# Folding pairs of weight tensors onto alternating partitions, with the last two blocks summed and multiplied as units of 64 rows

## The chip, the cores and the metric

One core of one Trainium2 chip runs the whole program. The metric is the device time of one execution in microseconds. The kernel before takes 394.47 us (median of 3 runs, 394.11 to 395.14).

## The reference

The kernel is one linear layer whose weight is put together at run time, added to its own input. N is 32, IN and OUT are 1024, and x holds 32 x 64 = 2048 tokens of 1024 numbers.

```python
dW = jnp.einsum('i,ijk->jk', scale * wscale, wq.astype(f32)) + jnp.dot(scale, wzp.astype(f32))
W  = weight + dW                      # 1024 x 1024; wq is 32 x 1024 x 1024 int32
db = jnp.einsum('i,ij->j', scale * bscale, bq.astype(f32)) + jnp.dot(scale, bzp.astype(f32))
return x + jnp.einsum('bsi,oi->bso', x, W) + bias + db
```

All arithmetic is in fp32. wq alone is 134 MB (32 tensors of 4.2 MB), x and the output are 8.4 MB each and weight is 4.2 MB.

## The kernel before, in words

**Staging.** x is loaded once into y (16 token tiles per partition), turned by PE against an identity and copied by ACT into xT, which stays. The output is later written over y, and stored from it. The residual is inside the weight: POOL adds an identity to the loaded weight at its diagonal (L194), so that the product yields x W' + x.

**Units.** The 1024 rows of the weight are 8 blocks of 128. Blocks 0 to 3 are taken as two units of 256 rows, with two neighbouring rows in one partition (2048 numbers a partition). Blocks 4 to 7 are units of one block, 1024 numbers a partition. The last block is cut again into two pieces along IN, of 512 numbers a partition. For each unit DVE runs over all 32 tensors: one SCALAR_TENSOR_TENSOR multiplies the integers of a tensor by its coefficient and adds them to the running sum. In the paired units (sum_paired, L219) each step waits for the step before it. In the single ones (sum_single, L236 to L245) even tensors add to W and odd ones to odd, so that a step waits only for the one before the last, and a TENSOR_TENSOR joins the two at the end.

**The ring.** SP issues the wq loads (L168) into a ring of 5 slots of 1 MB each; a slot is loaded again when DVE has used it. All loads are on SP's queue, in order. After the last of them SP waits for finished blocks and issues the stores: blocks 0 to 3 (rows of 2 KB), blocks 4 to 6 (rows of 1.5 KB), and the last block in four quarters (rows of 512 B, L179). The weight itself is loaded through ACT's queue, two units ahead (L337).

**From sum to output.** PE turns the block against the identity (turn_w, L286), ACT adds the zero point on the way to WT (L363). For each of four groups of 512 tokens (one bank of acc each) PE runs 8 matmuls of 128x512 (L318), ACT adds the bias on the way to yT (L379), PE turns it back (turn_back, L293) and ACT copies it into y (L384); for the last block DVE does this copy (L256). PE and ACT follow an order written out by hand: while a unit's product runs, DVE sums the next.

The end of the kernel runs so: last slot landed, last steps of the second piece, TENSOR_TENSOR, turn_w of four tiles, ACT, the second half of the last block's product (4 matmuls for each of the first bank, and so on), ACT, turn_back, DVE, and the last quarter's store.

Of the kernel before, what the change touches and what calls it, by code (L numbers as in the profile page):

```python
# [5 lines left out]
ALU = mybir.AluOpType  # L6
# [5 lines left out]
P = 128  # L12
BANK = 512
RING = 5
X_TILE = 4
PAIRED = 2


def cond_linear_residual(nc: bass.Bass, x, scale, wq, wscale, bq, bscale, zp, weight, bias, out):
# [8 lines left out]
    assert Q == 4 and N % 4 == 0 and TT % X_TILE == 0 and NB > 2 * PAIRED + 2  # L28


    units = [(u * 2 * P, 2) for u in range(PAIRED)] + [(b * P, 1) for b in range(2 * PAIRED, NB)]
    LAST = len(units) - 1

    blocks = [(u, j) for u, (_, r) in enumerate(units) for j in range(r)]

    pieces = [(u, 0, IN) for u in range(LAST)] + [(LAST, 0, IN // 2), (LAST, IN // 2, IN // 2)]

    turns = [(g, n) for g, (u, _, _) in enumerate(pieces) for n, (v, _) in enumerate(blocks) if u == v]

    def per_tile(g):  # L40
        u, _, kc = pieces[g]
        return SLOT // (units[u][1] * kc)


    tiles = [(g, i0, per_tile(g)) for g in range(len(pieces)) for i0 in range(0, N, per_tile(g))]

    def alternates(g):

        return units[pieces[g][0]][1] == 1


    piece_begun, piece_whole, tile_used = [], [], []
    steps = 0
    for g in range(len(pieces)):
        piece_begun.append(steps)
        for h, _, ni in tiles:
            if h == g:
                steps += ni
                tile_used.append(steps)
        steps += alternates(g)  # L60
        piece_whole.append(steps)
# [5 lines left out]
    with ctx:  # L67
# [9 lines left out]
        odd = sb("odd", [P, IN])  # L77
# [3 lines left out]
        ident = sb("ident", [P, P])  # L81
        scale_all = sb("scale_all", [P, N])
        wscale_all = sb("wscale_all", [P, N])
        zp_all = sb("zp_all", [P, N], I32)
        coef = sb("coef", [P, N])
        zp_terms = sb("zp_terms", [P, N])
# [5 lines left out]
        b_col = sb("b_col", [P, NB])  # L92
# [6 lines left out]
        weight_loaded = [sem(f"weight_loaded{s}") for s in range(2)]  # L99
# [3 lines left out]
        ident_zeroed = sem("ident_zeroed")  # L103
        ident_ready = sem("ident_ready")
        resid_added = sem("resid_added")
        setup = sem("setup")
        b_rows_ready = sem("b_rows_ready")
# [20 lines left out]
        def row_block(u, j, width):  # L128

            row0, r = units[u]  # L130
            return slice(row0 + j, row0 + (P - 1) * r + j + 1, r)

        def y_bank(q, n):
            u, j = blocks[n]
            return y[:, q * QT:(q + 1) * QT, row_block(u, j, OUT)]

        def as_bank(q):
            return acc[:, q, :].rearrange("p (t o) -> p t o", o=P)

        def tile_view(t):  # L140

            g, _, ni = tiles[t]
            u, _, kc = pieces[g]
            return ring[:, t % RING, 0:ni * units[u][1] * kc].rearrange("p (i k) -> p i k", i=ni)

        def w_part(g):
            u, k0, kc = pieces[g]
            return W[:, u % 2, k0:k0 + units[u][1] * kc]

        def unit_rows(rows, u):  # L150
            row0, r = units[u]
            return rows[row0:row0 + r * P, :].rearrange("(p r) k -> p (r k)", r=r)

        @block.sync
        def _(sp):
            for i in range(TT // X_TILE):
                sp.dma_start(y[:, i * X_TILE:(i + 1) * X_TILE, :], x_rows[:, i * X_TILE:(i + 1) * X_TILE, :]  # L157
                             ).then_inc(x_loaded[i], 16)
            for t, (g, i0, ni) in enumerate(tiles):
                u, k0, kc = pieces[g]  # L160
                row0, r = units[u]
                if t >= RING:
                    sp.wait_ge(summed, tile_used[t - RING])
                if r == 1:
                    src = wq[i0:i0 + ni, row0:row0 + P, k0:k0 + kc].rearrange("i p k -> p i k")
                else:
                    src = wq[i0:i0 + ni, row0:row0 + r * P, :].rearrange("i (p r) k -> p i (r k)", r=r)
                sp.dma_start(tile_view(t), src).then_inc(tile_loaded[t % RING], 16)  # L168

            def store(n0, n1):  # L170

                sp.wait_ge(banks_free, n1 * Q)
                sp.dma_start(out_rows[:, :, n0 * P:n1 * P], y[:, :, n0 * P:n1 * P]).then_inc(stored, 16)

            store(0, 2 * PAIRED)
            store(2 * PAIRED, NB - 1)
            for q in range(Q):
                sp.wait_ge(banks_free, (NB - 1) * Q + q + 1)
                sp.dma_start(out_rows[:, q * QT:(q + 1) * QT, (NB - 1) * P:], y_bank(q, NB - 1)).then_inc(stored, 16)  # L179
            sp.wait_ge(stored, 16 * (2 + Q))  # L180

        @block.gpsimd
        def _(pool):
            nc.gpsimd.memset(ident[:, :], 0.0).then_inc(ident_zeroed, 1)
            pool.wait_ge(ident_zeroed, 1)
            nc.gpsimd.affine_select(out=ident[:, :], in_=ident[:, :], compare_op=ALU.not_equal, fill=1.0,
                                    base=0, pattern=[[-1, P]], channel_multiplier=1).then_inc(ident_ready, 1)
            pool.wait_ge(ident_ready, 1)
            for u, (row0, r) in enumerate(units):
                pool.wait_ge(weight_loaded[u % 2], 16 * (u // 2 + 1))  # L190
                for j in range(r):
                    cols = row_block(u, j, IN)
                    diag = W[:, u % 2, j * IN + cols.start:j * IN + cols.stop:r]
                    nc.gpsimd.tensor_tensor(diag, diag, ident[:, :], ALU.add).then_inc(resid_added, 1)  # L194

        @block.vector
        def _(dve):
            dve.wait_ge(coefs_loaded, 3 * 16)
            nc.vector.tensor_tensor(coef[:, :], scale_all[:, :], wscale_all[:, :], ALU.mult).then_inc(setup, 1)  # L199
            nc.vector.tensor_tensor(zp_terms[:, :], scale_all[:, :], zp_all[:, :], ALU.mult).then_inc(setup, 1)  # L200
            dve.wait_ge(setup, 2)
            nc.vector.reduce_sum(zp_sum[:, :], zp_terms[:, :], axis=AX.X).then_inc(setup, 1)

# [3 lines left out]
            dve.wait_ge(setup, 4)  # L207
# [3 lines left out]
            def sum_paired(g):  # L211

                step = piece_begun[g]
                for t, (h, i0, _) in enumerate(tiles):
                    if h != g:
                        continue
                    dve.wait_ge(tile_loaded[t % RING], 16 * (t // RING + 1))
                    dve.wait_ge(summed, step)
                    nc.vector.scalar_tensor_tensor(  # L219
                        out=w_part(g), in0=tile_view(t)[:, 0, :], scalar=coef[:, i0:i0 + 1], in1=w_part(g),  # L220
                        op0=ALU.mult, op1=ALU.add).then_inc(summed, 1)
                    step += 1

            def sum_single(g):

                kc = pieces[g][2]
                step = piece_begun[g]
                for t, (h, i0, ni) in enumerate(tiles):
                    if h != g:
                        continue  # L230
                    dve.wait_ge(tile_loaded[t % RING], 16 * (t // RING + 1))
                    for i in range(i0, i0 + ni):
                        ints = tile_view(t)[:, i - i0, :]
                        dve.wait_ge(summed, max(step - 1, piece_begun[g]))  # L234
                        if i == 1:
                            nc.vector.tensor_scalar(odd[:, 0:kc], ints, coef[:, i:i + 1], None,  # L236
                                                    ALU.mult).then_inc(summed, 1)
                        else:
                            to = odd[:, 0:kc] if i % 2 else w_part(g)
                            nc.vector.scalar_tensor_tensor(  # L240
                                out=to, in0=ints, scalar=coef[:, i:i + 1], in1=to,
                                op0=ALU.mult, op1=ALU.add).then_inc(summed, 1)
                        step += 1
                dve.wait_ge(summed, step)
                nc.vector.tensor_tensor(w_part(g), w_part(g), odd[:, 0:kc], ALU.add).then_inc(summed, 1)  # L245

            for g, (u, _, _) in enumerate(pieces):
                dve.wait_ge(resid_added, sum(r for _, r in units[:u + 1]))
                if alternates(g):
                    sum_single(g)  # L250
                else:
                    sum_paired(g)

            for q in range(Q):
                dve.wait_ge(y_turned, (NB - 1) * Q + q + 1)
                nc.vector.tensor_copy(y_bank(q, NB - 1), as_bank(q)).then_inc(banks_free, 1)  # L256

        @block.tensor
        def _(pe):
# [12 lines left out]
            for n, (u, j) in enumerate(blocks):  # L272
                mm = nc.tensor.matmul(acc[:, 0, n:n + 1], b_rows[:, row_block(u, j, OUT)], b_coef[:, :],
                                      start=True, stop=True)
            mm.then_inc(b_done, 1)
            pe.wait_ge(xT_ready, TT)

            def turn_w(m):
                g, n = turns[m]
                u, k0, kc = pieces[g]  # L280
                j = blocks[n][1]
                pe.wait_ge(summed, piece_whole[g])
                if m >= 2:
# [146 lines left out]
```

## Time and profile before

| | |
|---|---|
| median of 3 runs | 394.47 us |
| profiled execution, its own time | 395.76 us |
| its span | 394.0 us |
| bytes moved by DMA | 155.52 MB, mean 395 GB/s |
| DVE busy | 319.4 us (81%) |
| PE busy | 269.8 us (68%) |
| ACT busy | 62.8 us (16%) |
| POOL busy | 8.0 us (2%) |

All times in the views are counted from the start of the span. The profiled execution was 1.3 us longer than the median run, and 1.8 us of its time lie outside its span. Busy shares are means over stages with different limits, so the stages have to be read one by one.

### The profile page before, as it was taken

The page shows a single profiled execution, that of the slowest core. Times are in us where ns is not written, and L with a number is a line of the kernel's source. Part 1 is how long each engine was busy: PE and PEld are TensorE (multiplying, and loading weights), DVE is VectorE, ACT ScalarE, POOL GpSimd, SP SyncE. Part 2 cuts the span into 40 slices and gives each one's busy share as a digit, 9 for nine tenths or more (in the row PEclk, how much of TensorE's full clock was granted, in tenths as well). Part 3 has the DMA queues.
Part 4 walks back from the last instruction along what each step waited for, and adds up shares of the span by engine and source line. Part 5 has one row for each costly group of instructions (what it writes and reads, how often), then busy time and mean ns, then how long its engine had stood idle before and what let it go on. Part 6 is the DMA issues. An engine that isn't in the chain of part 4 may idle for free.

```text
span 394.0 us, 2368 instructions
## 1 busy us (share of the span) xinstructions
PE 269.8 (68%) x848; PEld 139.2 (35%) x848; DVE 319.4 (81%) x239; ACT 62.8 (16%) x87; POOL 8.0 (2%) x14
## 2 busy tenths in 40 slices
PE   0991000000049999990299999999999959999796
PEld 0871000000034444440254444444454434444343
DVE  0014999999998999999989999999999999798602
ACT  1680000000011112110031121121121111111011
POOL 0002000000001000000000000000001000000000
PEclk9995555555559999996599999999999999999999
DMA  7999999999999999999999999999999999999993
GB/s 261 427 390 420 422 422 421 423 422 421 422 423 418 423 421 422 422 423 421 410 407 408 409 410 409 408 409 410 410 409 410 409 391 353 330 372 325 401 374 104
DMA packets 39037, 155.52 MB, mean 395 GB/s; under 512 B 2897, under 2 KB 6993, under 8 KB 30066
## 3 DMA queue, kind: packets, MB, share of 16 engines
q1 hardware_dynamic: 37536, 151.00, 96.3%
q10 hardware_dynamic: 1490, 4.38, 2.9%
q8 instruction: 6, 0.10, 0.1%
q14 instruction: 5, 0.04, 0.0%
HBM read 146.99 MB, written 8.39 MB: 394 GB/s over the span
## 4 chain that ended last, share of the span: by engine, by line
DMA 71%; DVE 22%; PE 5%; SPq 1%; issue 1%; ACT 0%; DVEq 0%; ACTq 0%
DMA ring<-_itok_Bx4096x_dram 71%; DVE W L219 11%; DVE W L240 5%; PE acc L318 4%; DVE odd L240 4%; DVE W L245 1%; DVE odd L236 1%; SPq L157 0%; PE acc L293 0%; SPq L168 0%; ACT yT L379 0%; ACT WT L363 0%; DVE y L256 0%; PE turn L286 0%; DVEq L234 0%
## 5 line engine op out<-in xcount | busy, mean ns | idle before, releaser
L318 PE MATMUL acc<-xT,WT 128*128 128x512 f32 x512 | 227.0, 599 | 3.3 <-ACT WT L363 3.3
L219 DVE SCALAR_TENSOR_TENSOR W<-ring,coef,W 128x2048 f32<-128x2048 int32 x64 | 150.5, 2351 | 16.0 <-POOL W L194 5.8
L318 PEld LDWEIGHTS acc<-xT,WT 128*128 128x128 f32 x512 | 96.5, 193 | 116.5 <-issue 112.1
L240 DVE SCALAR_TENSOR_TENSOR W<-ring,coef,W 128x1024 f32<-128x1024 int32 (+1 forms) x80 | 85.6, 1070 | 11.8 <-DMA ring<-_itok_Bx4096x_dram 8.8
L286 PE MATMUL turn<-ident,W 128*128 128x128 f32 x64 | 11.7, 350 | 105.3 <-DVE W L219 100.3
L240 DVE SCALAR_TENSOR_TENSOR odd<-ring,coef,odd 128x1024 f32<-128x1024 int32 (+1 forms) x75 | 79.8, 1064 | 0.0
L379 ACT ACTIVATE yT<-acc,b_col 128x512 f32<-128x512 f32 x32 | 22.0, 687 | 186.7 <-PE acc L318 186.7
L286 PEld LDWEIGHTS turn<-ident,W 128*128 128x128 f32 x64 | 10.1, 184 | 106.7 <-issue 83.2
L363 ACT ACTIVATE WT<-turn,zp_sum 128x1024 f32<-128x1024 f32 (+1 forms) x9 | 9.2, 1019 | 126.0 <-PE turn L286 126.0
L267 PE MATMUL turn<-ident,y 128*128 128x128 f32 x128 | 18.0, 299 | 11.0 <-DMA y<-in_x_dram 10.2
L293 PEld LDWEIGHTS acc<-ident,yT 128*128 128x128 f32 x128 | 15.8, 142 | 14.6 <-issue 12.7
L267 PEld LDWEIGHTS turn<-ident,y 128*128 128x128 f32 x128 | 15.7, 154 | 13.1 <-issue 10.6
L293 PE MATMUL acc<-ident,yT 128*128 128x128 f32 x128 | 19.6, 276 | 1.1 <-ACT yT L379 1.1
L352 ACT COPY xT<-turn 128x1024 f32<-128x1024 f32 x16 | 15.8, 1013 | 6.5 <-PE turn L267 6.3
L256 DVE COPY y<-acc 128x512 f32<-128x512 f32 x4 | 2.8, 691 | 17.4 <-PE acc L293 17.4
L384 ACT COPY y<-acc 128x512 f32<-128x512 f32 x28 | 16.4, 608 | 0.4 <-PE acc L293 0.4
L199 DVE TENSOR_TENSOR coef<-scale_all,wscale_all 128x32 f32<-128x32 f32 x1 | 0.2, 191 | 19.9 <-DMA zp_all<-in__lenS_dram 19.9
L194 POOL TENSOR_TENSOR W<-W,ident 128x128 f32<-128x128 f32 x8 | 7.3, 920 | 290.4 <-DMA W<-in_L_cond_weight_dram 290.4
L205 DVE MEMSET b_coef<- 1x1 f32 x1 | 0.1, 59 | 6.5 <-DMA WT<-in_L_cond_bias_dram 6.5
L245 DVE TENSOR_TENSOR W<-W,odd 128x1024 f32<-128x1024 f32 (+1 forms) x5 | 5.1, 1011 | 0.2
L236 DVE TENSOR_SCALAR odd<-ring,coef 128x1024 f32<-128x1024 int32 (+1 forms) x5 | 3.2, 639 | 0.0
L352 ACT ACT_TABLE_LOAD x1 | 1.3, 1283 | 6.5 <-issue 6.5
(13 smaller groups left out, 6.3 us busy)
## 6 DMA issues: line engine op xcount, KB each, us to landing
ring<-_itok_Bx4096x_dram SPq DMA_DIRECT2D x128, 1024.0 KB, 10.3
y<-in_x_dram SPq DMA_DIRECT2D x4, 2048.0 KB, 15.8
out_dram<-y SPq DMA_DIRECT2D x1, 4096.0 KB, 22.3
out_dram<-y SPq DMA_DIRECT2D x1, 3072.0 KB, 27.1
W<-in_L_cond_weight_dram ACTq DMA_DIRECT2D x2, 1024.0 KB, 29.5
W<-in_L_cond_weight_dram ACTq DMA_DIRECT2D x4, 512.0 KB, 7.7
out_dram<-y SPq DMA_DIRECT2D x4, 256.0 KB, 2.3
WT<-in_itok_Bx_dram ACTq DMA_DIRECT2D x1, 128.0 KB
```

Source lines behind the costliest of these rows:

```text
L194: nc.gpsimd.tensor_tensor(diag, diag, ident[:, :], ALU.add).then_inc(resid_added, 1)
L219: nc.vector.scalar_tensor_tensor(out=w_part(g), in0=tile_view(t)[:, 0, :], scalar=coef[:, i0:i0 + 1], in1=w_part(g), op0=ALU.mult, op1=ALU ...
L240: nc.vector.scalar_tensor_tensor(out=to, in0=ints, scalar=coef[:, i:i + 1], in1=to, op0=ALU.mult, op1=ALU.add).then_inc(summed, 1)
L245: nc.vector.tensor_tensor(w_part(g), w_part(g), odd[:, 0:kc], ALU.add).then_inc(summed, 1)
L267: mm = nc.tensor.transpose(turn[:, t % 2, k * P:(k + 1) * P], y[:, t, k * P:(k + 1) * P], ident[:, :])
L286: mm = nc.tensor.transpose(turn[:, m % 2, k * P:(k + 1) * P], W[:, u % 2, j * IN + k * P:j * IN + (k + 1) * P], ident[:, :])
L293: mm = nc.tensor.transpose(acc[:, q, t * P:(t + 1) * P], yT[:, q % 2, t * P:(t + 1) * P], ident[:, :])
L318: mm = nc.tensor.matmul(acc[:, q, :], WT[:, m % 2, k, :], xT[:, k, q * BANK:(q + 1) * BANK], start=(k == 0), stop=(k == KT - 1))
L352: nc.scalar.copy(xT[:, :, t * P:(t + 1) * P], turn[:, t % 2, :].rearrange("k (j p) -> k j p", p=P)).then_inc(xT_ready, 1)
L363: nc.scalar.activation(WT[:, m % 2, k0 // P:(k0 + kc) // P, :], turn[:, m % 2, k0:k0 + kc].rearrange("k (j p) -> k j p", p=P), ACT.Identit ...
L379: nc.scalar.activation(yT[:, q % 2, :], acc[:, q, :], ACT.Identity, bias=b_col[:, n:n + 1]).then_inc(yT_ready, 1)
L384: nc.scalar.copy(y_bank(q, n), as_bank(q)).then_inc(banks_free, 1)
```

## The change

**Folding.** Tensor i and tensor i + 16 are loaded side by side: of each pair of partitions the even one holds tensor i and the odd one tensor i + 16 of the same rows. A step of DVE therefore takes two tensors at once, with a column coef2 whose even partitions hold the coefficient of i and whose odd ones that of i + 16. A unit has 16 steps instead of 32. Each slot is filled by two DMAs of 64 partitions each (every second partition) instead of one DMA of 128. PE adds the two halves while it turns the block: it multiplies by fold, a 128x64 matrix with a one for both partitions of a pair.

**Units.** Blocks 0 to 5 are whole units: 128 rows, two neighbouring rows in one pair of partitions, 2048 numbers a partition, 16 chained steps. Blocks 6 and 7 are four units of 64 rows: 1024 numbers a partition, two tensors to a slot, steps that alternate between two running sums up to the 14th; then the TENSOR_TENSOR, and the last two steps one after the other. The last two slots of the last unit hold one tensor pair each.

**Weight.** It is loaded by SP, in the middle of its own loads, into a separate tile stage whose odd partitions are zero; the first step of a unit reads it from there. POOL adds the diagonal in two parts of 64 columns a block. Only the first block's weight goes through ACT's queue, ahead of the bias loads.

**Product of a 64-row unit.** WT has 64 columns. For each k PE runs two matmuls of 128x512 with the same 64 weight columns: one writes partitions 0 to 63 of a bank with one group of 512 tokens, the other partitions 64 to 127 with the next group. A unit has two banks instead of four, 16 transposes back are 8, and ACT's copies halve too. For the last unit the turning and ACT's part are cut in two by k.

**Stores.** Blocks 0 to 6 leave in one store (rows of 3.5 KB); the last block in two halves (rows of 512 B).

```diff
-PAIRED = 2
...
+    units = [(n * P, P) for n in range(WHOLE)] + [(n * P + h * H, H) for n in range(WHOLE, NB) for h in range(2)]
...
+                for a in range(2):
+                    if whole(u):
+                        to = ring[a:P:2, t % RING, :]
+                        src = wq[i + a * HALF, row0:row0 + rows, :].rearrange("(p r) k -> p (r k)", r=2)
+                    else:
+                        to = ring[a:P:2, t % RING, 0:ni * IN].rearrange("p (i k) -> p i k", k=IN)
+                        src = wq[i + a * HALF:i + a * HALF + ni, row0:row0 + rows, :].rearrange("i p k -> p i k")
+                    sp.dma_start(to, src).then_inc(tile_loaded[t % RING], 16)
...
+                load_tile(t)
+                if i == 8 and (u < WHOLE or u == WHOLE + 1):
+
+                    sp.wait_ge(summed, unit_begun[u] + 1)
+                    load_stage(u + 1 if u < WHOLE else NB - 1)
...
+            sp.wait_ge(banks_free, banks_before(LAST - 1))
+            sp.dma_start(out_rows[:, :, 0:(NB - 1) * P], y[:, :, 0:(NB - 1) * P]).then_inc(stored, 16)
+            for b in range(PAIRS):
+                sp.wait_ge(banks_free, banks_before(LAST) + b + 1)
+                sp.dma_start(out_rows[:, 2 * b * QT:2 * (b + 1) * QT, (NB - 1) * P:],
+                             y[:, 2 * b * QT:2 * (b + 1) * QT, (NB - 1) * P:]).then_inc(stored, 16)
...
+            nc.vector.tensor_scalar(coef2[:, :], coef[:, 0:HALF], half[:, 0:1], None, ALU.mult).then_inc(setup, 1)
...
+                    nc.vector.scalar_tensor_tensor(
+                        out=part, in0=ring[:, t % RING, :], scalar=coef2[:, i:i + 1],
+                        in1=part if i else stage[:, :], op0=ALU.mult, op1=ALU.add).then_inc(summed, 1)
...
+                    for i in range(i0, i0 + ni):
+                        if i == HALF - 2:
+                            dve.wait_ge(summed, step)
+                            nc.vector.tensor_tensor(part, part, odd, ALU.add).then_inc(summed, 1)
+                            step += 1
+                        paired = i < HALF - 2
...
+                        for j in range(2):
+                            at = k * P + j * H
+                            mm = nc.tensor.matmul(turn[:, u % 2, at:at + H],
+                                                  W[:, u % 2, j * IN + k * P:j * IN + (k + 1) * P], fold[:, :],
+                                                  start=True, stop=True)
...
+                    for k in range(KT):
+                        for h in range(2):
+                            at = (2 * b + h) * BANK
+                            if u == LAST and b == 0 and k == KT // 2:
+                                pe.wait_ge(WT_ready, LAST + 2)
+                            mm = nc.tensor.matmul(acc[h * H:(h + 1) * H, bank(u, b), :], WT[:, u % 2, k, 0:H],
+                                                  xT[:, k, at:at + BANK], start=(k == 0), stop=(k == KT - 1))
+                    mm.then_inc(bank_done, 1)
+                    if b:
+                        turn_back(u, b - 1)
+                turn_back(u, PAIRS - 1)
+                if u < LAST:
+                    turn_w(u + 1)
```

## Rows read from the trace of the kernel before

**Rows 1.** The page's slices: PE's granted clock and the bytes moved.

```profile
PEclk9995555555559999996599999999999999999999
...
GB/s 261 427 390 420 422 422 421 423 422 421 422 423 418 423 421 422 422 423 421 410 407 408 409 410 409 408 409 410 410 409 410 409 391 353 330 372 325 401 374 104
```

**Rows 2.** By stage: length, PE, PEld, DVE, ACT, POOL busy; clock, DMA share, GB/s.

```profile
122.00:194.00 72.00, 55.02 (x149) 25.49 (x147) 67.18 (x29) 8.76 (x14) 1.66 (x1) 0.91 1.01 421
...
194.70:238.30 43.60, 43.26 (x124) 22.07 (x124) 40.37 (x33) 8.90 (x13) 0.45 (x1) 0.96 1.03 409
238.30:280.70 42.40, 41.63 (x120) 19.87 (x119) 40.11 (x33) 7.10 (x11) 1.22 (x1) 1.00 1.03 409
280.70:323.00 42.30, 38.12 (x113) 18.31 (x111) 40.01 (x33) 7.63 (x12) 1.53 (x1) 1.00 1.03 406
323.00:347.00 24.00, 23.23 (x69) 11.42 (x70) 21.89 (x33) 4.33 (x7) 0.00 (x0) 1.00 1.00 351
...
371.00:384.60 13.60, 12.70 (x32) 6.00 (x33) 0.76 (x2) 2.06 (x3) 0.00 (x0) 0.87 1.00 376
```

**Rows 3.** The page's DMA issues: count, size, median us from issue to landing.

```profile
ring<-_itok_Bx4096x_dram SPq DMA_DIRECT2D x128, 1024.0 KB, 10.3
...
out_dram<-y SPq DMA_DIRECT2D x4, 256.0 KB, 2.3
```

**Rows 4.** Timeline of DVE: start us, length us, line, operation, idle before.

```profile
33.75 4.80 DVE L219 SCALAR_TENSOR_TENSOR W<-ring,coef,W 128x2048 f32<-128x2048 int32 x2 [5.79 <-POOL W L194]
...
101.78 22.02 DVE L219 SCALAR_TENSOR_TENSOR W<-ring,coef,W 128x2048 f32<-128x2048 int32 x9 [0.53 <-DMA ring<-_itok_Bx4096x_dram]
...
316.59 1.28 DVE L240 SCALAR_TENSOR_TENSOR W<-ring,coef,W 128x1024 f32<-128x1024 int32 x1
...
317.79 1.28 DVE L240 SCALAR_TENSOR_TENSOR odd<-ring,coef,odd 128x1024 f32<-128x1024 int32 x1
...
321.67 1.23 DVE L245 TENSOR_TENSOR W<-W,odd 128x1024 f32<-128x1024 f32 x1
...
323.03 0.75 DVE L240 SCALAR_TENSOR_TENSOR W<-ring,coef,W 128x512 f32<-128x512 int32 x1
```

**Rows 5.** Groups of instructions by shape: count, busy us, mean ns, idle before.

```profile
L318 PE MATMUL acc<-xT,WT 128*128 128x512 f32 x512 | 227.0, 599 | 3.3 <-ACT WT L363 3.3
...
L318 PEld LDWEIGHTS acc<-xT,WT 128*128 128x128 f32 x512 | 96.5, 193 | 116.5 <-issue 112.1 <-ACT WT L363 4.5
...
L379 ACT ACTIVATE yT<-acc,b_col 128x512 f32<-128x512 f32 x32 | 22.0, 687 | 186.7 <-PE acc L318 186.7
...
L363 ACT ACTIVATE WT<-turn,zp_sum 128x1024 f32<-128x1024 f32 x7 | 7.8, 1114 | 110.5 <-PE turn L286 110.5
...
L236 DVE TENSOR_SCALAR odd<-ring,coef 128x1024 f32<-128x1024 int32 x3 | 2.2, 746 | 0.0
```

**Rows 6.** Timeline of the end, from the last landed slot.

```profile
367.61 0.75 DVE L240 SCALAR_TENSOR_TENSOR W<-ring,coef,W 128x512 f32<-128x512 int32 x1 [0.30 <-DMA ring<-_itok_Bx4096x_dram]
...
371.12 0.66 PE L286 MATMUL turn<-ident,W 128*128 128x128 f32 x4 [1.61 <-DVE W L245]
...
385.40 3.60 PE L318 MATMUL acc<-xT,WT 128*128 128x512 f32 x8
...
390.53 0.69 DVE L256 COPY y<-acc 128x512 f32<-128x512 f32 x1 [0.37 <-PE acc L293]
```

**Rows 7.** Short stretches of the end, columns as in the stages.

```profile
373.00:376.00 3.00, 3.00 (x5) 1.12 (x5) 0.00 (x0) 0.00 (x0) 0.00 (x0) 0.54 1.05 407
...
384.00:386.00 2.00, 2.00 (x9) 1.12 (x8) 0.40 (x1) 0.69 (x1) 0.00 (x0) 1.00 0.42 136
...
392.00:394.00 2.00, 0.00 (x0) 0.00 (x0) 0.00 (x0) 0.00 (x0) 0.00 (x0) 0.70 0.49 138
```

**Rows 8.** Line 168, SP's issue of a ring load: ns min/median/max, first and last start.

```profile
L168 SPq DMA_DIRECT2D ring<-_itok_Bx4096x_dram x128: 327/367/652, 2.8 to 355.2; - x128
```

**Rows 9.** Line 219 alone: ns min/median/max, first and last start.

```profile
L219 DVE SCALAR_TENSOR_TENSOR W<-ring,coef,W x64: 2350/2351/2353, 33.7 to 192.1; 128x2048 f32<-128x2048 int32 x64
```

More of the change, by code:

```diff
@@ L81, in cond_linear_residual @@
         ident = sb("ident", [P, P])
+        pick = sb("pick", [P, 2, H])
+        fold = sb("fold", [P, H])
+        half = sb("half", [P, 2])
         scale_all = sb("scale_all", [P, N])
@@ L146, in w_part, with y_bank @@
[L146 to L152, printed above, removed]
+        def y_bank(u, b):
+            row0, rows = units[u]
+            if whole(u):
+                return y[:, b * QT:(b + 1) * QT, row0:row0 + rows]
+            return y[:, 2 * b * QT:2 * (b + 1) * QT, row0:row0 + rows].rearrange("p (h t) o -> p t h o", h=2)
@@ L154, in _, with load_tile @@
         @block.sync
         def _(sp):
+            def load_tile(t):
+                u, i, ni = tiles[t]
+                row0, rows = units[u]
+                for a in range(2):
+                    if whole(u):
+                        to = ring[a:P:2, t % RING, :]
[4 more added lines that the diff above has]
+                    sp.dma_start(to, src).then_inc(tile_loaded[t % RING], 16)
@@ L158, in _ @@
                              ).then_inc(x_loaded[i], 16)
[L159 to L161 removed]
+            for t, (u, i, _) in enumerate(tiles):
                 if t >= RING:
                     sp.wait_ge(summed, tile_used[t - RING])
[L164 to L180, printed above, removed]
+                load_tile(t)
@@ L216, in sum_paired, with landed, sum_whole @@
+            def landed(t):
+                dve.wait_ge(tile_loaded[t % RING], 32 * (t // RING + 1))
+            def sum_whole(u):
+                part = W[:, u % 2, :]
+                step = unit_begun[u]
+                dve.wait_ge(resid_added, 2 * (u + 1))
+                if u >= 2:
+                    dve.wait_ge(w_turned, u - 1)
+                for t, (v, i, _) in enumerate(tiles):
+                    if v != u:
                         continue
-                    dve.wait_ge(tile_loaded[t % RING], 16 * (t // RING + 1))
+                    landed(t)
@@ L271, in _ @@
             pe.wait_ge(b_rows_ready, 2)
-            for n, (u, j) in enumerate(blocks):
-                mm = nc.tensor.matmul(acc[:, 0, n:n + 1], b_rows[:, row_block(u, j, OUT)], b_coef[:, :],
-                                      start=True, stop=True)
+            for u, (row0, rows) in enumerate(units):
+                for p0 in range(0, P, rows):
+                    mm = nc.tensor.matmul(acc[p0:p0 + rows, 0, u:u + 1], b_rows[:, row0:row0 + rows], b_coef[:, :],
+                                          start=True, stop=True)
@@ L275, in _ @@
             mm.then_inc(b_done, 1)
             pe.wait_ge(xT_ready, TT)
[L278 to L283, printed above, removed]
-                    pe.wait_ge(WT_ready, m - 1)
-                for k in range(k0 // P, (k0 + kc) // P):
-                    mm = nc.tensor.transpose(turn[:, m % 2, k * P:(k + 1) * P],
-                                             W[:, u % 2, j * IN + k * P:j * IN + (k + 1) * P], ident[:, :])
+            pe.wait_ge(setup, 1)
@@ new lines, in turn_w @@
+            def turn_w(u):
+                pe.wait_ge(summed, unit_whole[u])
+                if u >= 2:
+                    pe.wait_ge(WT_ready, u - 1)
+                for k in range(KT):
+                    if whole(u):
+                        for j in range(2):
+                            at = k * P + j * H
+                            mm = nc.tensor.matmul(turn[:, u % 2, at:at + H],
+                                                  W[:, u % 2, j * IN + k * P:j * IN + (k + 1) * P], fold[:, :],
+                                                  start=True, stop=True)
+                    else:
+                        at = k * H if u < LAST or k < KT // 2 else BANK + (k - KT // 2) * H
+                        mm = nc.tensor.matmul(turn[:, u % 2, at:at + H],
+                                              half_sum(u, 0)[:, k * P:(k + 1) * P], fold[:, :], start=True, stop=True)
+                    if u == LAST and k == KT // 2 - 1:
+                        mm.then_inc(w_turned, 1)
@@ L328, in _ @@
+            turn_w(0)
+            pe.wait_ge(b_taken, 1)
+            for u in range(len(units)):
+                pe.wait_ge(WT_ready, u + 1)
+                if whole(u):
+                    product_whole(u)
+                else:
+                    product_half(u)
         @block.scalar
@@ new lines, in take_w @@
+            def take_w(u):
+                if u == LAST:
+                    n = KT // 2
+                    for i in range(2):
+                        act.wait_ge(w_turned, LAST + 1 + i)
+                        nc.scalar.activation(WT[:, u % 2, i * n:(i + 1) * n, 0:H],
+                                             turn[:, u % 2, i * BANK:i * BANK + n * H].rearrange("k (j c) -> k j c", c=H),
+                                             ACT.Identity, bias=zp_sum[:, 0:1]).then_inc(WT_ready, 1)
+                    return
+                act.wait_ge(w_turned, u + 1)
+                if whole(u):
+                    turned = turn[:, u % 2, :].rearrange("k (j r c) -> k j c r", r=2, c=H)
+                    to = WT[:, u % 2, :, :].rearrange("k j (c r) -> k j c r", r=2)
+                else:
+                    turned = turn[:, u % 2, 0:KT * H].rearrange("k (j c) -> k j c", c=H)
+                    to = WT[:, u % 2, :, 0:H]
+                nc.scalar.activation(to, turned, ACT.Identity, bias=zp_sum[:, 0:1]).then_inc(WT_ready, 1)
@@ new lines, in _ @@
+            for u in range(LAST + 1):
+                take_product(u, 0)
+                take_product(u, 1)
+                if whole(u):
+                    take_result(u, 0)
+                    take_product(u, 2)
+                    take_result(u, 1)
+                    take_product(u, 3)
+                    take_w(u + 1)
+                    take_result(u, 2)
+                    take_result(u, 3)
+                elif u < LAST:
+                    take_result(u, 0)
+                    take_result(u, 1)
+                    take_w(u + 1)
```

269 lines of the change are left out of this document (124 added, 145 removed).

## The prediction

> **What bounds the kernel now.** I read the slices of the page first, then the stages, then DVE's and PE's rows, then the end. The slices show bytes moving at 407 to 427 GB/s from the second slice to the thirty-second, with one dip to 390, and then 391, 353, 330, 372, 325 [rows 1]. By stage the DMA share stays at 1.0, and the rate follows the length of the pieces: 421 GB/s where a partition gets 8 KB at once, 406 to 409 where it gets 4 KB, 351 where it gets 2 KB [rows 2]. A slot lands 10.3 us after its issue with five of them open [rows 3], 2.5 us apart, so a fixed latency is hidden. DVE is close behind but not the bound: nine steps of 2048 run in 22.02 us, 2.45 each, where DMA needs 1.049 MB / 421 = 2.49; steps of 1024 that alternate between two sums start 1.20 apart, 2.40 a slot, where DMA needs 2.57 [rows 4]. PE works 55 of 72 us in the paired stage [rows 2], with matmuls of 599 ns in the mean over both levels of its clock [rows 5]. So up to the last slot this is a kernel of 134 MB through the ring, and the time follows the rate.
>
> After the last slot lands at 367.61 [rows 6] two things run side by side. The stores: 376 GB/s to 384.6 [rows 2]. And PE's way: last step, join, turn, 16 + 8 + 8 matmuls and the turnings back, the last quarter's copy at 390.53 [rows 6]. PE's way ends last; from 384 on DMA is less than half used [rows 7].
>
> **The change part by part, against the span of 394.0.**
>
> (a) Start, 0. The weight loaded up front falls from 2.1 to 0.5 MB, the rest comes one block at a time; when block 4 begins both kernels have loaded the same bytes (x, 64 slots, five ahead, five blocks of weight). Before, the first step began at 33.75 behind POOL [rows 4]. Now the first weight goes ahead of the bias loads and DVE waits for these instead; an earlier start by 2 us is my estimate, and it buys nothing. DMA would run dry only after x, five slots and that weight (14.2 MB), at about 38 us by the first slices [rows 1]; the first slot is free by 36. If the bias loads came 3 us later than before, that would cost 1 us or so.
>
> (b) Blocks 0 to 3, 0. Steps of 2048 before and after, pieces of 8 KB before and after. Block 4 begins its sum at 194.7 in both.
>
> (c) Blocks 4 and 5, -3.8. Before 43.6 + 42.4 = 86.0 us [rows 2]. Now they have pieces of 8 KB: 16.78 MB and 0.52 MB of weight a block at 421 GB/s, 41.1 each, 82.2. DVE needs 16 x 2.45 = 39.2 of each 41.1.
>
> (d) Blocks 6 and 7, -6.3. Before 42.3 us [rows 2] and 323.0 to 371.1, together 90.4. Now four units of 64 rows with pieces of 4 KB: 34.1 MB at 408 GB/s, 83.5 us. DVE for one unit: 1.20, 0.67 for the TENSOR_SCALAR (746 ns long [rows 5]), twelve steps of 1.20, the join, which takes 1.36 to the next start [rows 4], and two chained steps of 1.33: 20.4, four times 81.6. These are near each other, and each unit ends with three chained instructions, so I add 0.5 us: 84.0. The last sum ends at 194.7 + 82.2 + 84.0 = 360.9 instead of 371.1.
>
> (e) After the last sum, -3.4 (22.9 becomes 19.6). The last slot lands one step earlier, at 359.6. Before, 3.4 us at 409 and 13.6 at 376 GB/s followed the last landing, 6.5 MB [rows 2]; some of the 7.3 MB of stores had gone while the last slots were still landing. With rows of 3.5 KB I take the 407 GB/s of the undisturbed stretch [rows 7]: 16.0 us, to 375.6. The last block, 1.05 MB in rows of 512 B, is behind them: 136 GB/s at a share of 0.42 and 138 at 0.49 [rows 7] make about 300 at full share, 3.5 us, to 379.1; 1.0 for the completion (a lone quarter of 0.26 MB takes 2.3 from its issue [rows 3], of which 0.9 are bytes) and 0.4 to the end of the span: 380.5.
> PE's way, beside it: half the turn 0.67 [rows 6]; ACT on 256 numbers 0.47 (687 ns for 512, 1114 for 1024 [rows 5]); 16 pairs of matmuls, where eight single ones take 3.60 [rows 6], 0.43 each and 0.17 for the last one's way out. PE idles some 9 us before, so it starts at the lower clock, as it did before (0.54 of full clock between 373 and 376 [rows 7]): four pairs at 0.86, twelve at 0.43, 8.6. Then ACT 0.69, turning back 0.67, DVE 0.69, gaps 0.4: the last store is issued at 360.9 + 12.2 = 373.1 and alone would land at 375.4. The DMA queue ends 4.3 us later, so the queue is now what ends last, and the gain on PE's way is mostly under it.
>
> Edits that cost nothing: SP's second issue a slot (0.37 us [rows 8], 0.74 of 2.49; wait if an issue took over 1.2); PE's turn by fold, 16 matmuls of 64 columns, at most 16 x 0.35 = 5.6 us a block beside 27.5 of product and 2.4 of turning back, within 41.1; POOL's additions, which never stretched a step of DVE (2350 to 2353 ns over 64 [rows 9]); the stage loads in SP's queue, whose wait for the unit's first step is over by then (slot 8 waits for step 3 anyway). DVE's new waits for w_turned ask for turnings a unit or more old: unit 7 needs block 5's, done about 279, 18 us ahead. If PE fell a whole block behind, that would be the first stall.
>
> Sum: -3.8 - 6.3 - 3.4 = -13.5: span 380.5, the profiled execution's own time 395.76 - 13.5 = 382.3, and, since it was 1.3 above the median of the runs, **381.0 us**.
>
> **What no row shows.** A transfer to every second partition. From below the nearest row is the slowest loads, 351 GB/s [rows 2]: 134.2 MB would take 382 us instead of 321, +61. From above nothing is saved. I take 421 and 408, since the pieces are as long as in those rows and two halves are always open together. Two matmuls on halves of the columns: from below 0.43 a pair, from above 0.86, as in single file. I take 0.43: the weight load is half as wide (193 ns for 128 columns [rows 5]) and lies beside the matmul before it.
>
> **What the skill says to it.** The Trainium skill, DMA: Bandwidth & Descriptors, Rules for kernel authors, advises 128 partitions and at least 1 MiB a DMA, and says that two transfers to disjoint halves serialise; that speaks against the two DMAs of 0.5 MB. By the Trainium skill, SBUF — State Buffer, Door 1, a transfer's rate goes by how many ports its partitions reach, and every second of 128 still reaches all, so these halves are not the bad ones. The rule on size would be rival B below. The Trainium skill, TensorE: Matmul & The Clock Gate, Part 3, reports three column tiles at 2.38 times one, and that weight loads overlap running matmuls only in another row group, which two column halves don't have; by 2.38 of 3 a pair would take some 0.54 (an estimate), 1.8 us more on PE's way and none in the sum.
>
> **The rivals.**
> A: the column halves don't overlap, or their weight loads lie open (2 x 0.19 a pair): 32 matmuls in file, four at 0.86, 28 at 0.43, 15.5 instead of 8.6. The last store is issued at 380.0, lands at 382.3, span 382.7 or, with gaps and a later clock, 384: median 383.5. For it: the two share their rows and the moving side. Against: different outputs and weights.
> B: the transfers of half the size move at the lower of the two rates throughout: 103.8 MB of whole blocks at 408 instead of 421, +7.9: 389. DVE's margin of 5% would grow. For it: twice as many DMAs with half the bytes; against: ten open at once.
> C, the other side: the 64-partition loads lose more, because the DMA engines get in each other's way at the partitions they write. The ring's loads take 321 us, so the point from which it decides is 13.5 / 321 = 4.2% of rate, 403 GB/s in place of 421. At 10% the time is 381 + 32 = 413. For it: DMA share is 1.0 all along, nothing could hide it. Against: only that pieces and total bytes are unchanged.
> D: the change does what it says, but DVE's chained ends and the new waits put it ahead of DMA: 2 us a half unit, +8, 389; counted with B.
>
> **How the numbers follow.** Forecast 0.47, A 0.22, B with D 0.14, C 0.14, better than 378 0.03 (every load 3 GB/s faster). The range 378 to 391 takes in the first three, 0.83; C beyond is left out. The forecast's own range is 379 to 383. Within 0.3% (1.2 us, what a measurement tells from no change) lies a strip between B and C, 0.04; slower 0.13, nearly all C; faster 0.83.
>
> **What would show it.** Blocks 4 and 5: 41 us each between first steps, 421 GB/s. Four units at 21 us. DVE idle before steps on DMA. The last sum near 361. In the last product pairs of matmuls that start together, 0.43 apart once the clock is up. The last landing some 20 us after the last slot, DMA share 1.0 up to the last 2 us. It is wrong if the whole blocks run under 415 GB/s (B, C), if the matmuls of a pair start 0.43 apart (A), or if DVE has no idle time in the half units (D).

## The result and the profile after

The kernel after takes 393.47 us (median of 14 runs, 391.77 to 394.97), the kernel before, run beside it, 396.14 us (14 runs). The ratio is 0.9939, with a 95% interval from 0.9918 to 0.996: 0.6% faster. Forecast were 381.0 us and a range from 378 to 391, so the direction came true and the size did not. The span fell from 394.0 to 391.7 us, 2.3 instead of the 13.5 of the sum.

The page's slices of the kernel after, which answer to [rows 1]:

```profile
PE   0983000689979997999799988999799999999994
...
PEclk9998555579986999599959996899779999999999
DMA  7999999999999999999999999999999999999913
GB/s 261 421 393 420 422 422 421 422 422 418 424 418 425 418 422 422 421 422 420 421 422 422 422 420 423 419 421 417 409 410 410 410 409 410 410 408 417 419 68 107
```

The rate now stays at 408 to 425 GB/s from the fourth slice to the thirty-eighth; the sag at the end of [rows 1] is gone. But the last two slices are nearly empty of DMA while PE's digits are 9 and 4. The stages show the same; columns as in [rows 2]:

```profile
195.10:236.10 41.00, 37.96 (x113) 20.51 (x113) 37.63 (x16) 5.78 (x9) 1.54 (x2) 0.88 1.01 421
236.10:277.10 41.00, 37.90 (x112) 20.53 (x112) 37.58 (x16) 5.77 (x9) 1.49 (x2) 0.88 1.01 419
277.10:297.90 20.80, 20.35 (x63) 12.62 (x64) 19.54 (x18) 2.76 (x4) 0.00 (x0) 0.75 1.03 409
297.90:318.70 20.80, 20.47 (x75) 10.69 (x75) 19.36 (x17) 4.40 (x8) 1.88 (x2) 1.00 1.03 410
318.70:340.00 21.30, 20.32 (x107) 8.30 (x104) 20.96 (x19) 3.38 (x6) 0.00 (x0) 1.00 1.03 409
340.00:361.00 21.00, 20.02 (x106) 8.19 (x104) 20.62 (x18) 3.12 (x5) 0.00 (x0) 1.00 1.03 411
361.00:372.00 11.00, 10.80 (x62) 5.17 (x60) 0.76 (x1) 3.38 (x6) 0.00 (x0) 1.00 1.03 420
372.00:386.00 14.00, 13.80 (x69) 4.77 (x64) 0.49 (x1) 1.37 (x2) 0.00 (x0) 1.00 0.13 52
```

Whole blocks run at 421 and 419 GB/s in 41.0 us each, the 64-row units at 409 to 411 in about 21. From 277 to 386 us PE is busy in every stretch, and from 372 on the other engines are nearly idle. The timeline of PE from block 5's sum to the end, where L343 and L349 are turn_w, L368 and L386 the products of whole and 64-row units, L359 turn_back:

```profile
277.20 6.25 PE L343 MATMUL turn<-fold,W 128*128 128x64 f32 x32 [2.85 <-DVE W L266]
283.24 1.06 PE L359 MATMUL acc<-ident,yT 128*128 128x128 f32 x4
284.65 15.84 PE L368 MATMUL acc<-xT,WT 128*128 128x512 f32 x32 [0.35 <-ACT WT L450]
...
315.38 1.90 PE L349 MATMUL turn<-fold,W 128*128 128x64 f32 x16
317.11 0.61 PE L359 MATMUL acc<-ident,yT 128*128 128x128 f32 x4
318.05 13.96 PE L386 MATMUL acc<-xT,WT 128*64 128x512 f32 x64 [0.33 <-ACT WT L450]
...
335.96 13.95 PE L386 MATMUL acc<-xT,WT 128*64 128x512 f32 x64 [0.78 <-ACT WT L450]
...
353.87 13.95 PE L386 MATMUL acc<-xT,WT 128*64 128x512 f32 x64 [0.78 <-ACT WT L450]
...
369.11 1.90 PE L349 MATMUL turn<-fold,W 128*128 128x64 f32 x16
370.93 13.95 PE L386 MATMUL acc<-xT,WT 128*64 128x512 f32 x64
```

No product of a 64-row unit waits for DVE. With the blocks counted from 0, unit 6 is the first of the four 64-row units and unit 9 the last. Block 5's sum is there at 277.2 and unit 6's at 299.0 (the first line below, 296.43 + 2.61), but PE comes to unit 6 only at 315.4, 16.3 us late. From then on a unit takes 17.9 us of PE and 20.9 of DVE, so PE wins back 3 us a unit, and it is still 7.3 us late when it turns the last one at 369.1. The same unit and the end in DVE's timeline:

```profile
296.43 2.61 DVE L295 SCALAR_TENSOR_TENSOR W<-ring,coef,W 128x1024 f32<-128x1024 int32 x2
...
359.09 2.67 DVE L295 SCALAR_TENSOR_TENSOR W<-ring,coef,W 128x1024 f32<-128x1024 int32 x2
385.51 0.69 DVE L309 COPY y<-acc 128x512 f32<-128x512 f32 x1 [23.75 <-PE acc L359]
386.37 0.69 DVE L309 COPY y<-acc 128x512 f32<-128x512 f32 x1 [0.17 <-PE acc L359]
```

The last sum ends at 361.8, and 23.75 us pass before DVE gets its first result to copy. The DMA issues of the kernel after, and SP's timeline at the end:

```profile
out_dram<-y SPq DMA_DIRECT2D x1, 7168.0 KB, 24.0
...
out_dram<-y SPq DMA_DIRECT2D x2, 512.0 KB, 3.8
...
386.23 1.25 SPq L197 DMA_DIRECT2D out_dram<-y  x2
```

The store of blocks 0 to 6 was issued at 352.0 and landed at 376.0. The queue had been empty for 10 us when the last block's stores came.

### The profile page after: what moved, and what is told of

Same layout as the page of the kernel before. It is cut to its first block, busy times and chain, and to the rows that moved or that the text cites. A ratio compares the mean times of both kernels' runs of the same rounds, so it can differ in the third digit from the quotient of the medians.

```text
span 391.7 us, 3126 instructions
## 1 busy us (share of the span) xinstructions
PE 316.2 (81%) x1180; PEld 171.4 (44%) x1180; DVE 310.5 (79%) x176; ACT 63.4 (16%) x91; POOL 14.6 (4%) x26
## 4 chain that ended last, share of the span: by engine, by line
DMA 53%; PE 26%; DVE 14%; SPq 3%; ACT 2%; issue 1%; DVEq 0%
DMA ring<-_itok_Bx4096x_dram 53%; PE acc L386 14%; DVE W L266 14%; PE acc L368 8%; SPq L170 3%; PE turn L349 2%; PE turn L343 2%; PE acc L359 1%; ACT WT L450 1%; ACT yT L455 1%; SPq L181 0%; DVE y L309 0%; DVEq L265 0%; DVEq L252 0%
## 5 line engine op out<-in xcount | busy, mean ns | idle before, releaser
L266 DVE SCALAR_TENSOR_TENSOR W<-ring,coef,W 128x2048 f32<-128x2048 int32 x90 | 211.6, 2352 | 19.8 <-DMA ring<-_itok_Bx4096x_dram 9.9
L368 PE MATMUL acc<-xT,WT 128*128 128x512 f32 x384 | 180.5, 628 | 3.1 <-ACT WT L450 3.1
L368 PEld LDWEIGHTS acc<-xT,WT 128*128 128x128 f32 x384 | 76.1, 203 | 96.1 <-issue 92.4
L343 PE MATMUL turn<-fold,W 128*128 128x64 f32 x192 | 37.1, 383 | 52.2 <-DVE W L266 52.2
L295 DVE SCALAR_TENSOR_TENSOR W<-ring,coef,W 128x1024 f32<-128x1024 int32 x56 | 68.8, 1281 | 2.3 <-DMA ring<-_itok_Bx4096x_dram 1.5
L343 PEld LDWEIGHTS turn<-fold,W 128*128 128x128 f32 x192 | 36.0, 293 | 53.4 <-issue 39.3
L386 PE MATMUL acc<-xT,WT 128*64 128x512 f32 x256 | 55.8, 594 | 1.9 <-ACT WT L450 1.9
L386 PEld LDWEIGHTS acc<-xT,WT 128*64 128x64 f32 x256 | 18.0, 137 | 36.8 <-issue 34.3
L359 PEld LDWEIGHTS acc<-ident,yT 128*128 128x128 f32 x128 | 17.2, 159 | 14.5 <-issue 12.7
L359 PE MATMUL acc<-ident,yT 128*128 128x128 f32 x128 | 22.0, 299 | 0.8 <-ACT yT L455 0.8
L224 POOL TENSOR_TENSOR stage<-stage,pick 128x64 f32<-128x64 f32 x16 | 11.6, 744 | 295.8 <-DMA stage<-in_L_cond_weight_dram 295.8
L266 DVE SCALAR_TENSOR_TENSOR W<-ring,coef,stage 128x2048 f32<-128x2048 int32 x6 | 14.1, 2348 | 1.4 <-DMA ring<-_itok_Bx4096x_dram 1.4
L349 PE MATMUL turn<-fold,W 128*128 128x64 f32 x64 | 7.6, 272 | 0.0
L349 PEld LDWEIGHTS turn<-fold,W 128*128 128x128 f32 x64 | 7.5, 192 | 0.0
```

The lines of the kernel that those rows point to most:

```text
L266: nc.vector.scalar_tensor_tensor(out=part, in0=ring[:, t % RING, :], scalar=coef2[:, i:i + 1], in1=part if i else stage[:, :], op0=ALU.mul ...
L295: nc.vector.scalar_tensor_tensor(out=to, in0=ints(t, i - i0), scalar=coef2[:, i:i + 1], in1=to if i else stage[:, h * IN:(h + 1) * IN], op ...
L343: mm = nc.tensor.matmul(turn[:, u % 2, at:at + H], W[:, u % 2, j * IN + k * P:j * IN + (k + 1) * P], fold[:, :], start=True, stop=True)
L349: mm = nc.tensor.matmul(turn[:, u % 2, at:at + H], half_sum(u, 0)[:, k * P:(k + 1) * P], fold[:, :], start=True, stop=True)
L359: mm = nc.tensor.transpose(acc[:, bank(u, b), t * P:(t + 1) * P], yT[:, at % 2, t * P:(t + 1) * P], ident[:, :])
L368: mm = nc.tensor.matmul(acc[:, q, :], WT[:, u % 2, k, :], xT[:, k, q * BANK:(q + 1) * BANK], start=(k == 0), stop=(k == KT - 1))
```

## The experiments

Each is the changed kernel with an edit. Spans are those of the profiled executions; ratios are to the kernel before, in runs side by side. A record is what the group lines count with an x.

**Four whole blocks, eight units of 64 rows.**

```diff
-    WHOLE = NB - 2
+    WHOLE = NB - 4
...
-                if i == 8 and (u < WHOLE or u == WHOLE + 1):
+                if i == 8 and (u < WHOLE or (u - WHOLE) % 2 == 1 and u < LAST):
...
-                    load_stage(u + 1 if u < WHOLE else NB - 1)
+                    load_stage(u + 1 if u < WHOLE else WHOLE + (u - WHOLE + 1) // 2)
```

> The changed kernel with four whole blocks and eight units of 64 rows. Theory 1 (PE is a block's product behind the sums when the 64-row units begin, and catches up only 3 us a unit, 17.9 us of work against 20.8 us of sums): with eight units PE has caught up by the seventh, the last sum moves from 361.7 to about 364 (two more blocks with pieces of 4 KB), the last product starts right behind it, and the span falls from 391.7 to about 388. Theory 2 (what is missing lies in DMA, the stores and the end of the queue): the span grows by the 2.5 us of slower loads, to 394.

Measured: 389.98 us, ratio 0.9871 (0.9855 to 0.9887), span 388.1. PE's timeline at the end:

```profile
323.10 3.44 PE L349 MATMUL turn<-fold,W 128*128 128x64 f32 x16 [1.86 <-DVE W L295]
327.32 15.37 PE L386 MATMUL acc<-xT,WT 128*64 128x512 f32 x64 [0.78 <-ACT WT L450]
...
365.37 2.00 PE L349 MATMUL turn<-fold,W 128*128 128x64 f32 x16 [0.83 <-DVE W L295]
367.30 13.95 PE L386 MATMUL acc<-xT,WT 128*64 128x512 f32 x64
```

From 323 on PE waits for DVE again: it has caught up in the sixth of the eight 64-row units, and theory 1 had said by the seventh. The last sum came 3.5 us later than in the kernel after (365.3, about 364 expected), and the span still shrank by 3.6.

**Column halves in file.**

```diff
-                    for k in range(KT):
-                        for h in range(2):
+                    for h in range(2):
+                        for k in range(KT):
...
-                            if u == LAST and b == 0 and k == KT // 2:
+                            if u == LAST and b == 0 and h == 0 and k == KT // 2:
```

> The changed kernel, but in a 64-row unit all eight matmuls of one column half come before the eight of the other, so that neighbours never sit on different halves. Theory 1 (the two halves do run at once, and a pair takes 0.87 us because each fp32 matmul is two passes of 0.43): a unit's product grows from 14.0 to 27.9 us, four units by 56, span about 447. Rival (the halves don't overlap, and the pairs that start together are only how the trace writes them): the span stays at 391.7.

Measured: 428.25 us in one run, span 426.4. The product of a unit takes 22.7 us:

```profile
344.46 22.70 PE L386 MATMUL acc<-xT,WT 128*64 128x512 f32 x64 [0.78 <-ACT WT L450]
```

That lies between the 14.0 of the rival, which it excludes, and the 27.9 of theory 1. The weight loads (PEld) show both patterns. First the kernel after, then this one where h changes for the first time in a unit; the last figure of a line counts records:

```profile
340.74 0.14 PEld L386 LDWEIGHTS acc<-xT,WT 128*64 128x64 f32 x2 [0.29 <-issue]
341.17 0.14 PEld L386 LDWEIGHTS acc<-xT,WT 128*64 128x64 f32 x2 [0.29 <-issue]
```

```profile
349.24 0.14 PEld L386 LDWEIGHTS acc<-xT,WT 128*64 128x64 f32 x1 [0.29 <-issue]
349.67 0.19 PEld L386 LDWEIGHTS acc<-xT,WT 128*64 128x64 f32 x3 [0.29 <-issue]
350.10 0.20 PEld L386 LDWEIGHTS acc<-xT,WT 128*64 128x64 f32 x2 [0.23 <-issue]
350.53 0.20 PEld L386 LDWEIGHTS acc<-xT,WT 128*64 128x64 f32 x2 [0.23 <-issue]
351.01 0.14 PEld L386 LDWEIGHTS acc<-xT,WT 128*64 128x64 f32 x1 [0.29 <-issue]
```

In the kernel after two records go in every 0.43 us. In file it is one every 0.43, except where the half changes: there four records of the new half go in beside the last of the old. Three such places in a unit take about 12 of the 64 steps away, and 52 steps of 0.43 us are 22.4, near the 22.7 measured. So the halves do run at once, and my 27.9 was too high because at each change four records of the new half run beside the last of the old.

**Half the product.**

```diff
-                    for k in range(KT):
+                    for k in range(KT // 2):
                         for h in range(2):
...
-                                                  xT[:, k, at:at + BANK], start=(k == 0), stop=(k == KT - 1))
+                                                  xT[:, k, at:at + BANK], start=(k == 0), stop=(k == KT // 2 - 1))
```

> The changed kernel, but the products of the four 64-row units run over the first half of k only (half of the product is left out), so that a unit's product takes the 7 us that the prediction had given it. Theory 1 (the only mis-sized term is the length of that product): PE has caught up before the last unit, last sum near 361.5, span about 381, as forecast. Theory 2 (stores or DMA set the end): the span stays within 2 us of 391.7.

Measured: 382.87 us in one run, span 381.1. PE's timeline, then SP's, and a short stretch of the end with the columns of [rows 2]:

```profile
361.77 3.67 PE L349 MATMUL turn<-fold,W 128*128 128x64 f32 x16 [6.37 <-DVE W L295]
365.38 8.85 PE L386 MATMUL acc<-xT,WT 128*64 128x512 f32 x32
...
375.56 1.25 SPq L197 DMA_DIRECT2D out_dram<-y  x2
...
372.00:376.00 4.00, 3.47 (x20) 1.31 (x16) 0.98 (x2) 0.69 (x1) 0.00 (x0) 1.00 0.45 185
```

With the length that the prediction gave to a product, PE waits 6.37 us for the last sum, starts at the lower clock, takes 8.85 us for the product (forecast 8.6), and the span is 0.6 us from the 380.5 of the sum. That it comes so near is in part luck. The forecast had the DMA queue end last; here the stores of blocks 0 to 6 had landed at 374.9 (share 0.45 from 372 to 376) before the first store of the last block was issued at 375.6, and PE's way ended last after all. It issued the last store at 376.4 instead of 373.1, mostly because the turning at the lower clock took 3.67 us before the product could begin, where the sum had 1.14 for half the turning and ACT's part; and that store took 4.2 us to land instead of 2.3. These two misses used up the slack that the sum had given the queue.

**The clock kept up.**

```diff
+            def keep_busy(u, n):
+                if u >= 2:
+                    pe.wait_ge(WT_ready, u - 1)
+                for _ in range(n):
+                    nc.tensor.matmul(turn[:, u % 2, 0:BANK], WT[:, (u - 1) % 2, 0, :], xT[:, 0, 0:BANK],
+                                     start=True, stop=True)
...
             def turn_w(u):
+                if 0 < u < WHOLE:
+                    keep_busy(u, 2 if u == 1 else 8)
                 pe.wait_ge(summed, unit_whole[u])
```

> The changed kernel with matmuls of no use (2 before the second whole block's turning, 8 before each later whole one, 0.86 us each) in the time in which PE waits for a sum, so that its clock doesn't fall. Theory 1 (the PE chain from block 5's sum to the end sets the time, and it begins at half clock: turning 6.25 us for 3.5, first product 2 us longer): the chain is 4 to 5 us shorter, span about 387. Theory 2 (PE's chain is not what ends last, or the clock stays down): 391.7.

Measured: 389.14 us, ratio 0.985 (0.9832 to 0.9869), span 387.3, 4.4 less. Block 5's turning and first two banks, and the last product:

```profile
269.64 7.03 PE L338 MATMUL turn<-xT,WT 128*128 128x512 f32 x16
277.06 3.79 PE L352 MATMUL turn<-fold,W 128*128 128x64 f32 x32 [0.39 <-DVE W L266]
...
282.05 14.00 PE L377 MATMUL acc<-xT,WT 128*128 128x512 f32 x32 [0.76 <-ACT WT L459]
...
366.49 13.95 PE L395 MATMUL acc<-xT,WT 128*64 128x512 f32 x64
```

Turning takes 3.79 us for 6.25 and two banks 14.00 for 15.84. The last product starts at 366.5 instead of 370.9, and all of that is in the time: PE's chain from 277 on does set the end. (The last sum came 1.1 us later here, at 362.9, after a wait of 1.25 us on DMA whose reason stays open; PE was not yet waiting for it.)

**The clock kept up, and PE's order.** On top of the edit before:

```diff
-                turn_back(u, PAIRS - 1)
                 if u < LAST:
                     turn_w(u + 1)
+                turn_back(u, PAIRS - 1)
...
                     take_result(u, 0)
-                    take_result(u, 1)
                     take_w(u + 1)
+                    take_result(u, 1)
```

> The kernel with the clock kept up, and in the 64-row units PE turns the next unit ahead of its last turning back (ACT takes it in the same order), so that the 0.78 us in which PE waits for WT in each unit lie beside the turning back. Theory 1 (PE's chain from block 5's sum on sets the time, until the last sum itself does): the last product starts at about 364.4 instead of 366.5, where the last sum (near 362) becomes the limit, span about 385. Theory 2 (something outside PE's chain is the limit at 387): no change, 387.3.

Measured: 387.94 us, ratio 0.9801 (0.977 to 0.9832), span 386.1, the fastest that computes the whole result. PE reaches the last unit ahead of its sum:

```profile
362.88 2.00 PE L358 MATMUL turn<-fold,W 128*128 128x64 f32 x16 [0.54 <-DVE W L295]
364.71 0.61 PE L368 MATMUL acc<-ident,yT 128*128 128x128 f32 x4
365.25 13.95 PE L395 MATMUL acc<-xT,WT 128*64 128x512 f32 x64
```

It gained 1.2 of the 2.1 us hoped for. About 0.4 of the rest is the last turning back, which now stands between the turning and the product (2.4 us from one to the other, 1.9 in the first experiment); the other part is the last sum, which came at 362.8 and not near 362. This sum is the limit here: the end, 386.1, is 23.3 behind it.

**Four whole blocks and the clock.** The edits of the first and the fourth experiment together.

> Four whole blocks and eight 64-row units, with the clock kept up through the whole blocks. Theory 1 (with eight units PE has caught up in any case, and the last sum plus the last product and store set the end): nothing gained over four whole blocks alone, span about 388. Rival (the clock kept up is worth its 4.4 us by itself, wherever PE stands): 383.7.

Measured: 391.28 us, ratio 0.9908 (0.9876 to 0.9941), span 388.3, against 388.1 without the extra matmuls. The nine runs lie from 389.9 to 393.3: three agree with the first experiment's 389.9 to 390.2, six are 1 to 3 us longer, and why is open. So the median says little, but the span of 383.7 that the rival asks for is excluded: keeping the clock up gains nothing here once PE has caught up.

**The folding alone.** All blocks whole; the code for the 64-row units falls away.

```diff
-    WHOLE = NB - 2
+    WHOLE = NB
...
+            for b in range(Q):
+                sp.wait_ge(banks_free, banks_before(LAST) + b + 1)
+                sp.dma_start(out_rows[:, b * QT:(b + 1) * QT, (NB - 1) * P:],
+                             y[:, b * QT:(b + 1) * QT, (NB - 1) * P:]).then_inc(stored, 16)
```

> The folding alone: all eight blocks whole, no 64-row units, the last block's stores in four quarters. Theory 1 (DMA sets the sums, then PE needs a block's turning and product): pieces of 8 KB to the end, last sum near 359; then 6.3 us of turning, 1.1 of ACT, 29.5 of product at first at half clock, and about 6 from the last bank to the end: span about 402, so that the 64-row units are worth some 10 us and the fold by itself is slower than the kernel before. Rival (the stores behind the last slot set the end, 18 to 20 us after it): span about 380.

Measured: 401.44 us (4 runs from 398.15 to 402.44), ratio 1.0126 (1.0068 to 1.0184), span 400.5.

```profile
357.66 6.00 PE L343 MATMUL turn<-fold,W 128*128 128x64 f32 x32 [1.43 <-DVE W L266]
...
364.86 16.11 PE L366 MATMUL acc<-xT,WT 128*128 128x512 f32 x32 [0.35 <-ACT WT L449]
```

The last sum is the earliest of all, 357.6, 13.5 us ahead of the kernel before, and only the second experiment ends later. By itself the fold loses: it moves the bytes faster and leaves a whole block's turning and product behind the last of them, where the kernel before had half a product. The 64-row units are worth 8.8 us between the two spans, and 8.0 between the medians.

## Why the prediction failed, by its own steps

**(a) and (b), start and blocks 0 to 3: right.** The first step began at 30.2 (3.5 us earlier, I had said 2) and it bought nothing: block 4 began at 195.2, forecast 194.7.

**(c) Blocks 4 and 5: right.** 195.2 to 277.4 is 82.2 us, forecast 82.2. Two DMAs of 64 partitions, every second one, run at 419 to 421 GB/s. Rivals B and C are out. The Trainium skill, DMA: Bandwidth & Descriptors, Rules for kernel authors, asks for 128 partitions and 1 MiB a DMA. With ten halves of 0.5 MB open the trace shows no loss, 421 GB/s as before [rows 2]. The map of ports in the Trainium skill, SBUF — State Buffer, Door 1, by which every second partition still reaches all ports, agrees with the 421 GB/s.

**(d) Blocks 6 and 7: right.** 277.4 to 361.8 is 84.4 us, forecast 84.0. Rival D's price, 2 us a unit, did not come. Its sign did in half: before the steps of units 8 and 9 DVE's timeline shows no wait for DMA. But these units took 20.5 and 20.4 us, no longer than the 20.4 that the sum gave DVE. DVE and DMA are level here, and neither has anything in reserve.

**(e) After the last sum: wrong.** Forecast 19.6 us, measured 29.9. The stores of blocks 0 to 6 landed at 376.0, forecast 375.6. What failed is the term "16 pairs of matmuls, where eight single ones take 3.60 [rows 6], 0.43 each". The row of 3.60 us counts eight records, and one fp32 matmul of 128x512 leaves two records in the trace. A count of the code shows it: 8 blocks x 4 banks x 8 k are 256 matmuls, and [rows 5] count 512; the kernel after has 128 at L386, and its page counts 256:

```profile
L386 PE MATMUL acc<-xT,WT 128*64 128x512 f32 x256 | 55.8, 594 | 1.9 <-ACT WT L450 1.9
```

The transposes leave one each (128 in the code and 128 records at L359). So the eight records are four matmuls, one matmul takes 0.86 us at the full clock, and a pair takes 0.87, not 0.43. The Trainium skill, FP8 and Floating Point Precision, TensorE Precision Notes, says that true fp32 takes four passes through the array; 4 x 512 columns at 2.4 GHz are 0.853 us (an estimate), and the trace agrees with 0.86. The same miscount stands in the kernel before's end: "16 + 8 + 8 matmuls" are records.

This one length counts twice.

- The last product takes 13.95 us instead of 8.6: 5.4.
- PE starts it 7.7 us later after the last sum than the forecast had it, nearly all of it the 7.3 us of backlog. A unit costs PE 17.9 us, not 11, so the 16.3 us by which PE is behind when unit 6 is summed melt by only 3 us a unit. I had asked whether PE keeps up with the whole blocks, and left unasked what is still open when units half as long follow. The measured lengths add up to the start of the last product: 277.2 + 38.2 (block 5) + 3 x 17.9 + 1.8 (the last turning) = 370.9.

Together with a last sum 0.9 later they put the last store's issue at 387.1, forecast 373.1: 0.9 + 7.7 + 5.4 = 14.0. Two smaller terms meet it. By the sum's own figures the queue ends at 380.1 and PE's store at 375.4, so the slack was 4.7 us and not 4.3. And the last store took 4.2 us from its issue to its landing, where I had the 2.3 of a quarter for a half of twice the size: 1.9. So 14.0 + 1.9 - 4.7 = 11.2, which is 391.7 - 380.5. "The queue is now what ends last" failed with it: the queue was empty for 10 us, and PE's way ended last. The half product, where only the length of the products is changed, gives 381.1.

**The column halves: right.** They overlap fully, and rival A is out as a mechanism, though its time of 383.5 was nearer: it had doubled the product's length for another reason. The Trainium skill, TensorE: Matmul & The Clock Gate, Part 3, has it in its list of what overlaps that weight loads overlap running matmuls only in another row group; just before, it also lets loads into a background weight buffer go ahead. These pairs share all rows, and two loads go in every 0.43 us beside running matmuls; against the narrower sentence the measurement decides. Without the overlap the change would have been slower than before: the order in file, in which only 12 of a unit's 32 overlapping steps are left, is at 428.

**The clock at the end: wrong, without cost.** I expected the last product to begin at the lower clock. PE had no gap over 0.8 us, and its granted clock is 1.00 from 298 us on. The turning by fold took 6.25 us at block 5, at a granted clock of 0.58, more than the "at most" 5.6. It was called hidden, and there it is on PE's chain, as the clock experiment shows.

## What to carry to other kernels

Before taking a duration from a group, compare its count with the number of instructions in the code; for these fp32 matmuls a record was half of one. When the units at the end get smaller, follow the second engine's backlog from the last large unit on, work a unit against supply a unit, and not only the last unit's own chain. A gain on the DMA queue is worth what the work behind the last byte leaves of it: the fold alone brought the last sum 13.5 us forward and lost 1.3%.

## What the runs showed that I had not expected

- Where one column half's matmuls follow the other's, four records of the new half overlap with the old by themselves (22.7 us for 64 records instead of 27.9).
- The waits of 2.1 to 2.9 us before the turnings of blocks 1 to 5 were each followed by a granted clock near 0.6 through the turning, and block 5's first bank still began at the lower level (turning 6.25 us against 3.79, two banks 15.84 against 14.00). With matmuls of no use in these waits (two before block 1's turning, eight before each later one) the clock was 1.00 from 195 us to the last product, and the end came 4.4 us earlier.
- An issue on SP's queue to every second partition took 0.60 us in the median (0.47 at the least) where one to 128 neighbouring partitions took 0.37. Two of them still fit in 2.49 us.

The median issue is in the line of the ring's loads in the kernel after:

```profile
L170 SPq DMA_DIRECT2D ring<-_itok_Bx4096x_dram x258: 471/597/1849, 2.9 to 351.1; - x129
```
